# A transformer block with a routed FFN on one core: the last three loop steps written out as a drain of their own

**Trace summary.** The page is one execution under the profiler, slowest core; times in us unless marked ns, Lnnn a source line. Parts: engine busy times, 40 slices in busy tenths (PEclk is TensorE's granted clock), DMA queues, the critical chain, the costliest instruction groups (busy, mean ns, idle before and its releaser), DMA issues. The chain is left out here.

```text
span 1130.2 us, 18742 instructions
## 1 busy us (share of the span) xinstructions
PE 939.0 (83%) x4851; PEld 669.3 (59%) x4851; DVE 847.3 (75%) x2445; ACT 567.3 (50%) x1412; POOL 769.8 (68%) x980
## 2 busy tenths in 40 slices
PE   1678999999999999999899998899965348899970
PEld 0345766666666676766666666666644325677650
DVE  2688888888888888888888878888877563166445
ACT  2335666665666656667676555566643113233320
POOL 3477777677776777777888666588876457057770
PEclk9988999999999999999999999999998568999995
DMA  9993000000000000000000000000000001044438
GB/s 238 260 223 23 1 1 1 2 1 1 2 1 1 1 2 1 1 1 1 1 1 1 1 1 1 1 11 10 11 20 10 12 27 55 27 119 137 136 93 230
DMA packets 67345, 47.16 MB, mean 42 GB/s; under 512 B 22386, under 2 KB 58658, under 8 KB 67114
## 3 DMA queue, kind: packets, MB, share of 16 engines
q1 hardware_dynamic: 52792, 32.77, 12.4%
q0 software_dynamic: 4608, 9.51, 2.5%
q10 hardware_dynamic: 9842, 3.69, 1.4%
HBM read 24.71 MB, written 21.23 MB: 41 GB/s over the span
## 5 line engine op out<-in xcount | busy, mean ns | idle before, releaser
L1199 POOL TENSOR_TENSOR kv<-qk,v 128x1024 f32<-128x1024 f32 x128 | 252.6, 1974 | 4.7 <-DVE qk L1627 4.4
L1313 PE MATMUL ps<-kv,tri 128*128 128x384 f32 (+1 forms) x768 | 247.2, 459 | 0.0
L1633 DVE TENSOR_TENSOR prod<-ps,qk 128x1152 f32<-128x1152 f32 x128 | 173.1, 1352 | 52.8 <-PE ps L1313 52.8
L1313 PEld LDWEIGHTS ps<-kv,tri 128*128 128x128 f32 x768 | 139.2, 195 | 70.3 <-issue 4.6
L1641 DVE TENSOR_REDUCE red<-prod 128x144 f32<-128x1152 f32 x128 | 173.2, 1353 | 4.4
L1362 PE MATMUL ps<-x1T,w 128*128 128x512 f32 x256 | 134.8, 608 | 7.7 <-ACT hT L1496 4.2
L1351 PE MATMUL ps<-w,hT 128*128 128x128 f32 x1024 | 133.0, 286 | 5.1 <-issue 3.6
L1351 PEld LDWEIGHTS ps<-w,hT 128*128 128x128 f32 x1024 | 126.9, 202 | 17.0 <-issue 17.0
L842 POOL DMA_INDIRECT expert_out_scratch<-kv,dest_u x80 | 77.9, 974 | 66.0 <-DVE kv L1030 44.6
L1467 ACT ACTIVATE rl<-ps 128x256 f32<-128x256 f32 x128 | 48.7, 380 | 130.4 <-PE ps L1301 130.1
L1301 PE MATMUL ps<-wqkv,xT 128*128 128x384 f32 x256 | 108.1, 505 | 0.0
(11 more groups left out here) (225 smaller groups left out, 2135.1 us busy)
## 6 DMA issues: line engine op xcount, KB each, us to landing
kv<-expert_in_scratch SPq DMA_DIRECT2D x16, 330.0 KB, 3.0
expert_in_scratch<-room SPq DMA_DIRECT2D x16, 325.0 KB, 11.7
expert_out_scratch<-room SPq DMA_DIRECT2D x4, 1024.0 KB, 10.7
mod<-mod_scratch SPq DMA_DIRECT2D x1, 2304.0 KB, 9.0
x_wide<-in_L_attn_x_dram SPq DMA_DIRECT2D x8, 256.0 KB, 6.4
ewg<-in_L_ffn_w_gate_dram SPq DMA_DIRECT2D x16, 88.0 KB
expert_out_scratch<-kv,dest_u POOLq DMA_INDIRECT x80
w<-in_L_attn_W_dram SPq DMA_DIRECT2D x1, 1024.0 KB, 9.9
```

Source lines behind the costliest of these rows:

```text
L1199: pool.tensor_tensor(kv[:, n, 0:HD * D].rearrange("p (e h d) -> p e h d", e=HD, h=H), qk[:, n, 1, :].rearrange("p (h d) -> p h d", h=H).un ...
L1313: mm = pe.matmul(ps_cum[:, j, 0:columns], tri[:, :], kv[:, n, j * CB:j * CB + columns], start=True, stop=True)
L1633: dve.tensor_tensor(prod[:, :].rearrange("p (b e c) -> p b e c", b=3, e=3), ps_cum.rearrange("p b (e c) -> p b e c", e=3), qk[:, n, 0, :]. ...
```

**Starting point.**

| What | Value |
|---|---|
| Median of 3 runs | 1130.89 us (1130.69 to 1134.49) |
| Profiled execution: time / span | 1131.91 us / 1130.2 us |
| PE busy | 939.0 us (83%) |
| VectorE (DVE) busy | 847.3 us (75%) |
| GpSimd (POOL) busy | 769.8 us (68%) |
| ScalarE (ACT) busy | 567.3 us (50%) |

**Task.**

```python
h = _layernorm(x) * (1 + ca) + sa
for l in range(4):                     # _L0_attn_ref
    att = causal_linear_attention(elu(h@Wq+bq)+1, elu(h@Wk+bk)+1, h@Wv+bv)   # chunks of 128
    h = _ln(h + att @ Wo[l] + bo[l], g1[l], be1[l])
    h = _ln(h + gelu(h @ W1[l] + b1[l]) @ W2[l] + b2[l], g2[l], be2[l])
x = x + ga * _ln(h, gf, bef)           # f norm
h = _layernorm(x) * (1 + cb) + sb      # g norm
probs = softmax(h @ router_w + router_b); vals, idx = top_k(probs, 2)
# every token goes to its two experts, up to C = ceil(1.25*2N/16) per expert, in token order
x = x + gb * (h + shared_mlp(h) + sum_k vals_k * expert[idx_k](h))
```

**Patch.** The loop now runs 32 bodies, and every engine has a `drain()` of its own that writes out the last three. The FFN of step 30 goes to bank 7, its first matmuls alternate between banks 3 and 5, and the FFN of step 31 accumulates four tiles in four banks, chunk by chunk behind its GELUs. Half of step 31's first norm and the whole of its second are done on VectorE in two passes (subtract and gain, then scale and add). Rows 5 and 6 get their f and g norms from ScalarE and VectorE in the tail, rows 3 to 7 are routed in the groups (3, 4), (5, 6), (7) instead of (3), (4, 5), (6), (7), and the route's short chains lose some operations. In the loop, the turned h of rows 0 to 2 and their counts use the bank of the FFN's hidden layer (`ps_h`, bank 5) while it is idle, and the counts of rows 0 to 2 are one group. The bias of the logits is one matmul for four tiles. Of the helpers that the cut diff calls, `root2`, `shift_2` and `scale_2` are GpSimd's pieces of the second norm (reciprocal root, shift, gain and bias), `x1_turned` and `x1_out` turn the first norm's result and copy it out, `last_in` is one first-layer matmul of the FFN, `last_gelu` its GELU, and `scatter_next(n)` issues the next n scatters of rows 0 to 2, of which 14 stand in the loop, then 3, 2 and the rest in the drain.

```diff
-        LOOP_COUNTS = {(28, 0): (0,), (28, 1): (1,)}
+        COUNTS_AT = (28, 0)
         LOOP_ROWS = 3
-        NORM_ROWS = 4
-        ROUTES = ((0, 3), (3, 4), (4, 6), (6, 7), (7, 8))
-        COUNTS = ((0, 2), (2, 3), (3, 4), (4, 6), (6, 7), (7, 8))
-        LOOP_PARTS = 2
+        LAST_BANKS = (0, 1, 4, 6)
+        F_BY_ACT, G_BY_ACT = (0, 1, 2, 3, 5, 6), (0, 1, 2, 5, 6)
+        ROUTES = ((0, 3), (3, 5), (5, 7), (7, 8))
...
+            o = logits_of(b, b + 1)
+            pe.matmul(o.rearrange("p (n e) -> p n e", e=E), ones3[:, :], rb3.unsqueeze(1).to_broadcast([P, NT, E]), start=True, stop=False)
-                o = logits_of(b, b + 1)[:, n * E:(n + 1) * E]
-                pe.matmul(o, ones3[:, :], rb3, start=True, stop=False)
-                mm = pe.matmul(o, hT_all[:, (b * NT + n) * P:(b * NT + n + 1) * P], rw[:, :], start=False, stop=True)
...
+                dve_then(dve, dve.scalar_tensor_tensor(out=ranks[:, 0:count, :], in0=lg[:, part, :], scalar=1.0, in1=by_rank,
+                                                       op0=ALU.is_ge, op1=ALU.mult))
...
-            scatter_row(late, late + 2 * NT)
+            pool_f_root(pool, 7)
+            scatter_row(late, late + 3)
             pool_g_root(pool, 6)
-            pool_f_root(pool, 7)
-            scatter_row(late + 2 * NT, late + 2 * NT + 3)
+            scatter_row(late + 3, late + 5)
             pool_g_root(pool, 7)
-            scatter_row(late + 2 * NT + 3, 2 * TILES)
+            scatter_row(late + 5, 2 * TILES)
...
+            pe.wait_ge(gelu_done, TILES * L)
+            pe_turn(pe, 3, ps[:, 3, :])
+            pe_logits(pe, 3)
+            pe_turn(pe, 4, ps[:, 3, :])
+            pe_logits(pe, 4)
+            pe.wait_ge(y2_done, TILES * L)
+            pe_counts(pe, 1)
+            pe_turn(pe, 5, ps[:, 3, :])
+            pe_logits(pe, 5)
             pe_turn(pe, 6, ps[:, 3, :])
             pe_logits(pe, 6)
-            pe_counts(pe, 3)
-            pe.wait_ge(y2_done, TILES * L)
             shared(0)
-            pe_counts(pe, 4)
+            pe_counts(pe, 2)
             pe_turn(pe, 7, ps[:, 3, :])
             pe_logits(pe, 7)
             shared(1)
             shared_down(0)
-            pe_counts(pe, 5)
+            pe_counts(pe, 3)
...
+            act_turned(act, 3, ps[:, 3, :])
+            act_f_norm(act, 5)
+            act_turned(act, 4, ps[:, 3, :])
+            act_route(act, 1)
+            act_g_norm(act, 5)
+            act_f_norm(act, 6)
+            act_turned(act, 5, ps[:, 3, :])
+            act_g_norm(act, 6)
             act_turned(act, 6, ps[:, 3, :])
-            act_route(act, 3)
+            act_route(act, 2)
             shared_gates(0)
             act_turned(act, 7, ps[:, 3, :])
...
+            f_mult(dve, 5)
+            f_add(dve, 5)
+            dve_g_statistics(dve, 5)
+            dve_f_statistics(dve, 6)
+            dve_logits_shift(dve, 3, 5)
+            dve_route_choose(dve, 1, 0)
             dve_f_statistics(dve, 7)
+            dve_route_choose(dve, 1, 1)
+            dve_route_weights(dve, 1)
+            g_mult(dve, 5)
+            dve_route_pick(dve, 1)
+            dve_route_place(dve, 1)
+            g_add(dve, 5)
+            f_mult(dve, 6)
             dve_f_centre(dve, 7)
-            dve_logits_shift(dve, 6, 7)
+            f_add(dve, 6)
             dve_f_finish(dve, 7)
+            dve_g_statistics(dve, 6)
             dve_g_statistics(dve, 7)
+            g_mult(dve, 6)
             dve_g_centre(dve, 7)
-            dve_route_choose(dve, 3, 0)
+            g_add(dve, 6)
             dve_g_finish(dve, 7)
-            dve_route_choose(dve, 3, 1)
-            dve_route_weights(dve, 3)
-            dve_route_pick(dve, 3, 4)
-            dve_route_place(dve, 3)
+            dve_logits_shift(dve, 5, 7)
+            dve_route_choose(dve, 2, 0)
+            dve_route_choose(dve, 2, 1)
+            dve_route_weights(dve, 2)
+            dve_route_pick(dve, 2)
+            dve_route_place(dve, 2)
...
+                scatter_next(2)
+                root2(last - 2, mv2, var2[:, :], rstd2[:, :])
...
+                scale_2(last - 2)
+                pool_g_root(pool, 3)
+                root2(last - 1, last_mean_var, var2[:, :], rstd2[:, :])
+                shift_2(last - 1, last_mean_var)
+                pool_f_root(pool, 4)
+                root2(last, z_mean_var, z_small[:, 0, :], z_small[:, 2, :])
+                pool_g_root(pool, 4)
+                scale_2(last - 1)
+                scatter_next(2 * LOOP_ROWS * NT - scattered[0])
+                pool_f_root(pool, 5)
+                pool_g_root(pool, 5)
+                pool_f_root(pool, 6)
...
-                    for b in due(LOOP_TURN, i, s):
-                        wait(pe, att_t_sb, T - 1)
-                        pe_turn(pe, b, ps_t)
...
+                    for b in due(LOOP_TURN, i, s):
+                        wait(pe, gelu_done, i - 8)
+                        pe_turn(pe, b, ps_h)
+                    if (i // NT, s) == COUNTS_AT:
+                        wait(pe, gelu_done, i - 8)
+                        pe_counts(pe, 0)
...
+                wait(pe, gelu_done, tiles - 4)
+                wait(pe, y1_done, tiles)
+                wait(pe, y2_done, tiles - 8)
+                for n in range(NT):
+                    for j in range(FC):
+                        mm = pe.matmul(ps[:, 7, n * P:(n + 1) * P], hT[:, j, n * P:(n + 1) * P], w2[:, LAYER[last - 1], j, :],
+                                       start=(j == 0), stop=(j == FC - 1))
+                    mm.then_inc(w2_ps, 1)
+                wait(pe, att_t_sb, tiles)
+                x1_turned(last, 6)
+                wait(pe, x1t_sb, tiles)
+                last_in(last, 0)
+                last_in(last, 1)
+                wait(pe, p_done, tiles)
+                for j in range(FC):
+                    wait(pe, gelu_done, tiles - 4 + j + 1)
+                    if j + 2 < FC:
+                        last_in(last, j + 2)
+                    for n, bank in enumerate(LAST_BANKS):
+                        mm = pe.matmul(ps[:, bank, 0:D], hT[:, j, n * P:(n + 1) * P], w2[:, LAYER[last], j, :],
+                                       start=(j == 0), stop=(j == FC - 1))
+                        if j == FC - 1:
+                            mm.then_inc(w2_ps, 1)
...
+                for j in range(FC):
+                    last_gelu(last - 1, j)
+                att_out(tiles - 1)
+                norm2(STEPS * NT)
+                x1_out(last, 6)
+                for j in range(FC):
+                    last_gelu(last, j)
+                wait(act, xg2_done, tiles - 8)
+                wait(act, shift2_ready, tiles - 4)
+                for n in range(NT):
+                    act.activation(xn2[:, n, :], y2_30[:, n, :], ACT.Identity, bias=shift2[:, n:n + 1], scale=rstd2[:, n:n + 1]
+                                   ).then_inc(norm2_done, 1)
...
+                dve_g_statistics(dve, 3)
+                wait(dve, w2_ps, tiles - 4)
+                before = ORDER[last - 1] * NT
+                dve.tensor_tensor(y2_30[:, :, :], ps[:, 7, :].rearrange("p (n d) -> p n d", n=NT), X[:, before:before + NT, :], ALU.add
+                                  ).then_inc(y2_done, NT)
+                wait(dve, y2_done, tiles - 4)
+                wait(dve, mv2_done, tiles - 8)
+                for n in range(NT):
+                    dve.bn_stats(st2[:, n, :], y2_30[:, n, :]).then_inc(st2_done, 1)
+                wait(dve, st2_done, tiles - 4)
+                for n in range(NT):
+                    dve.bn_aggr(last_mean_var[:, n, :], st2[:, n, :]).then_inc(mv2_done, 1)
+                dve_g_centre(dve, 3)
+                dve_f_statistics(dve, 4)
+                dve_g_finish(dve, 3)
+                dve_f_centre(dve, 4)
+                dve_f_finish(dve, 4)
+                dve_g_statistics(dve, 4)
+                for n, bank in enumerate(LAST_BANKS):
+                    wait(dve, w2_ps, tiles - 4 + n + 1)
+                    dve.tensor_tensor(y2_31[:, n, :], ps[:, bank, 0:D], X[:, at + n, :], ALU.add).then_inc(y2_done, 1)
+                for n in range(NT):
+                    wait(dve, y2_done, tiles - 4 + n + 1)
+                    dve.bn_stats(z_st[:, n, :], y2_31[:, n, :]).then_inc(st2_done, 1)
+                wait(dve, st2_done, tiles)
+                for n in range(NT):
+                    dve.bn_aggr(z_mean_var[:, n, :], z_st[:, n, :]).then_inc(mv2_done, 1)
+                wait(dve, mv2_done, tiles)
+                for n in range(NT):
+                    ins = dve.scalar_tensor_tensor(out=ps[:, 7, n * P:(n + 1) * P], in0=y2_31[:, n, :], scalar=z_mean_var[:, n, 0:1],
+                                                   in1=gains[:, 2, layer, :], op0=ALU.subtract, op1=ALU.mult)
+                ins.then_inc(q["z_scaled"], 1)
+                dve_g_centre(dve, 4)
+                wait(dve, q["z_scaled"], B + 1)
+                wait(dve, rstd2_ready, tiles)
```

(102 more changed lines are left out.)

338 lines of the change are left out of this document (170 added, 168 removed).

**Estimate beforehand.** Queue order between the step loop and the shared MLP was taken as the bound, with no engine full. 16 us gained at the third shared row, moving forward whole, and at most 2 us in the loop gave 1115 us, range 1106 to 1124.

**After the run.** The edit saved 3.2% of the run time.

The kernel with the change took 1096.36 us (median of 4, 1093.42 to 1096.96), the kernel before 1130.79 us (1130.36 to 1134.49) on the same chip. The ratio is 0.9683 with a 95% interval of 0.9657 to 0.971: about 34 us, or 3.2%, faster.

A forecast was written before the change was run, and what follows sets the result against it.

The forecast's parts named there:

- the drain up to row 7's h: Drain: last FFN's sums ready near 862 instead of 884, VectorE's passes start near 876, row 7's h near 903, 22 us earlier.
- the five scatters: GpSimd's queue in the drain: five scatters at 1.26 us each, 6.3 us, stand ahead of row 5's f root.
- why the sums are early: Last FFN in the drain: accumulating while its GELUs run, sums ready near 862 instead of 884.
- the step from row 7's h to the third shared row: Drain: rows 5 and 6 routed together after row 7's h near 903; second shared row near 916, third near 928.
- the drain's term: Third row of the shared MLP on TensorE: near 928 instead of 944.23, 16 us gained.
- the loop: Step loop: the moved turns and counts change at most 2 us.
- what follows moves forward whole: After the third shared row: everything moves forward whole; scatters should end near 946 and not bind.
- row 5's turn at 909.12: TensorE in the kernel before: stands idle 20.90 us before it turns row 5 at 909.12.

**Why the prediction was right in direction and too small in size.**

**The main cause, and what shows it.** Of the 35.1 us between the two profiled executions, 21.9 were gained in the written-out drain, 8.4 in the loop, 4.0 in the expert stage, and 0.7 ahead of step 20. In the drain, 13.4 of the 21.5 us gained at the third row of the shared MLP come from the order of short work in two queues. On GpSimd, row 6's g root no longer stands behind eight scatters: that one line moved in the kernel before made the third row come 7.0 us earlier, and the kernel took 1123.8 us, 0.9902 (0.9868 to 0.9936) of the 1135.7 us that the kernel before took beside it. On VectorE, row 7's last norms and the placing of rows 3 and 4 are done before row 6's h: put behind it in the new kernel (with TensorE's count and GpSimd's roots moved to suit), they made the third shared row 6.4 us later, and the kernel took 1103.6 us, 0.9748 (0.972 to 0.9775) of the time before instead of 0.9683 (0.9657 to 0.971). With them out of the way the route of rows 5 and 6 fits beside the first shared row, and TensorE's wait of 9.76 us for it is gone; with them put behind, it was back as 9.12 us. The remaining 8.1 us at the third shared row are between these two kernels: 5.9 of them are an earlier h of row 6, and 2.1 a shorter way from the second shared row to the third. These 8.1 us were read from the traces and not taken apart by a run; the earlier last FFN, the last norms and the shorter route are what could have given them.

**Right: the drain up to row 7's h.** The prediction put the last FFN's sums near 862 us, VectorE's start behind the five scatters near 876, and row 7's h near 903, 22 us earlier than before. Counted without what the loop had gained by then (9.05 us), the trace has 858.4, 876.4 and 903.5: row 7's h came 31.0 us earlier, 9.05 of it from the loop and 21.9 from the drain. The five scatters do stand there: VectorE waited 10.45 us for row 5's f norm, whose root follows them. From that start to row 7's h it took 27.1 us, where about 25 were forecast. The scatters ended at 937.5 us, ahead of the last copy of the shared MLP at 954, and did not bind, as forecast.

**Right in part: why the sums are early.** The prediction gave the accumulation behind the GELUs as the reason. With the second layer run tile by tile behind all GELUs the time was 1097.8 us, 0.9673 of the time before where the change has 0.9683, and the sums were taken up at the same place, because VectorE reaches them only behind row 4's second statistics. What is left as their cause are the separate banks and the order of the drain; that is argued, and no run took them apart. The number was met without its reason. The 884 us that it was compared with is when VectorE took up the first half of these sums before; the second half followed at 888.31.

**Wrong: the step from row 7's h to the third shared row.** It was given 25 us (903 to 928) and took 19.3 (894.43 to 913.72). The prediction put the routing of rows 5 and 6 in series between row 7's h and the second shared row. It runs on VectorE from 895.84 to 900.7 us while TensorE does the first shared row (895.64 to 901), so the second row came 9.3 us behind row 7's h and not 13; the third came 10.0 us behind the second and not 12. TensorE then did the second row at a granted clock of 1.00 of full speed (2.4 GHz) between 903 and 907 us, having been busy for all of 895 to 901; before the change the row ran at 0.57 between 931 and 937, behind a wait of 9.76 us, and took 5.3 us instead of 2.8. Part of that was paid by the first row, which ran at 0.50 (1.2 GHz) between 895 and 901 and took 5.5 us, where it had taken 3.9. Together the drain's term was 16 us in the forecast and 21.5 at the same place.

**Wrong: the loop.** The moved turns and counts were to change "at most 2 us". They gained 8.4. With the three turns put back into the bank that attention uses, 6.3 us came back and the time was 1104.6 us (0.9735 of the 1135.7 us before, 0.97 to 0.9769). The bank is what the wait shows, with the places in the two queues that go with it: in the shared bank the turned h has to be copied out by ScalarE before the next q's transpose can write there, and ScalarE did a table load of 1.28 us first, so TensorE waited 2.25, 1.81 and 1.81 us for that copy in the three bodies with a turn. In the FFN's idle bank the next q's transpose follows the turn without a wait. The page "ScalarE: Activation LUTs" of the Trainium skill, section "What ACT_TABLE_LOAD costs", gives about 1283 ns for a table load, and the trace agrees with its 1.28 us. The other 2.1 us weren't isolated. Most of them lie in the body that routes rows 0 to 2, which gained 2.4 us (the bodies after it gave 0.8 back): there the route's chain lost two operations of about 0.35 us, and one operation that takes 0.36 us in the new trace took 2.00 us in the old. That long one (703.38 to 705.38) stood beside a GpSimd product at 703.03 to 705.16. The page "SBUF — State Buffer" of the Trainium skill, section "SBUF: two separate sides", says that VectorE and GpSimd can lock each other out of a shared port pair for a whole instruction; the rows fit that, and no run here isolated it.

**Wrong: "what follows moves forward whole".** The expert stage became 4.0 us shorter though its code is unchanged, which the forecast did not have. It took 117.0 to 118.0 us in every kernel with the new drain and 121.0 and 123.7 us in both with the old one. The difference is TensorE's waiting for the experts' rows: 4.9 us in the kernel before, 0.6 with the change, 0.6 to 1.6 in the other kernels with the new drain, and 6.8 in the other one with the old. With the old drain, every third expert has a weight load whose issue holds SyncE for 1.3 to 2.2 us, as in SyncE's timeline of the kernel before:

```profile
999.92 0.43 SPq L404 DMA_DIRECT2D ewg<-in_L_ffn_w_up_dram  x1
...
1006.28 1.78 SPq L404 DMA_DIRECT2D ewg<-in_L_ffn_w_up_dram  x1
```

and TensorE then waits for the expert's rows:

```profile
1009.62 0.76 PE L892 MATMUL ps<-ident,kv 128*128 128x128 f32 x5 [1.16 <-DMA kv<-expert_in_scratch]
```

The load of these rows had been issued just ahead of the long one; it landed after 4.1 us, where the median of all experts is 3.0. With the new drain the long issue falls on another load and takes 0.65 to 1.05 us. In both traces it goes with a transfer of 16 KB on a queue that the profile calls "instruction", about every 20 us: each of the seven long issues ended 0.3 to 0.4 us after such a transfer did. Before, the transfer began 0.2 us into the issue and took 1.3 us; with the change it began 0.3 to 0.95 us ahead of the issue. So it looks as if the changed drain shifted the expert stage against these transfers, and as if they hold the issue and the rows; that is argued from the times, and no run moved a transfer.

**A wrong name.** The prediction, and the caption of the VectorE rows ahead of it, spoke of row 5's turn at 909.12, and of row 5's g root behind eight scatters and g finish at 907.93. All belong to row 6; row 5 had been turned at 876.33. The number in the sum wasn't touched by it.

**The sum.** 1115 rested on 16 us. The loop added 9.05 us up to step 31 (with the 0.7 ahead of the change), the drain 5.5 more at the third shared row, and the stretch behind it 4.6 more: 19.1 us, against the 18.6 by which the forecast was too high.

**What to carry to other kernels.**

When several engines drain a pipeline, list for each queue the short items that another engine waits for, and put them ahead of the long ones that nobody waits for yet: a root of about 1 us ahead of eight scatters was worth 7 us. A small side product in a bank that the main loop needs can cost the whole time until its reader gets to it, table loads included (here 1.8 to 2.25 us each time); put it into a bank that is idle there. When you forecast, ask of each pass on the path which of them can run beside TensorE's work, since counting them one behind the other made this forecast 4 us too long in a single stretch.

**What the runs showed of the hardware that was not expected.**

- TensorE's rate in the drain follows its waits. The second shared row took 2.8 us (granted clock 1.00 between 903 and 907 us, the level of 2.4 GHz) where TensorE had been busy through the first. Behind a wait for a route it took 5.3 us (9.76 us of waiting, before the change; clock 0.57 from 931 to 937), 5.1 us (4.22 us, row 7's norms behind row 6's h; 0.58 from 906 to 912) and 4.3 us (9.12 us, the placing of rows 3 and 4 behind it too). A wait that was removed paid twice, though less the second time than the second row alone shows: the first two rows together took 9.2 us before and 8.3 after.
- An issue of a weight load on SyncE that takes 0.43 us elsewhere took 1.3 to 2.2 us at every third expert with the old drain, and 0.65 to 1.05 us with the new one, with the same loads issued. In the kernels before and after, each ended 0.3 to 0.4 us after a 16 KB transfer on an instruction queue, which came about every 20 us.
